# Second attention as one flat program per engine, with tiles turned by transposing DMA transfers

### What is the reference?

```python
kv = jnp.concatenate([xn @ Wkv, ln @ Wkv], axis=1)
kv = kv.reshape(b, n + m, 2, h, d)
k = kv[:, :, 0].transpose(0, 2, 1, 3)
v = kv[:, :, 1].transpose(0, 2, 1, 3)
qn = rmsnorm(q, qn_g) * scale
kn = rmsnorm(k, kn_g)
sim = jnp.einsum('bhid,bhjd->bhij', qn, kn)
...
attn = jax.nn.softmax(sim.astype(jnp.float32), axis=-1).astype(sim.dtype)
out = jnp.einsum('bhij,bhjd->bhid', attn, v)
out = out.transpose(0, 2, 1, 3).reshape(b, m, h * d)
return out @ Wout + bout
```

### Which lines change?

Each engine gets a list of its own (CYCLE), which is unrolled over the 16 units; each < says that an event runs one unit ahead, each > one unit behind. The transposes on TensorE and their copies on VectorE are replaced by transposing DMA transfers from the natural tile to the stack, issued by SyncE, six for a unit. They are counted on two semaphores, and each waits for the one two before it. The scratch banks serve k, q, v, o, m and a. The steps of the inverse root are events of their own. The order of the first unit is that of the cycle without what doesn't exist yet: its norms and low parts, which VectorE did, go to GpSimd. A few small loads share a semaphore.

```diff
-TURNED_BY = "V"
-ATTENDED_BY = "A"
-HALVES = 2 * PU * 2 * (KT // WIDE)
-ORDER = [
-    "r00 norm2 s00 L00 s01 P1 w0 tk0 norm3 hi2 k0 w1 n L01 hi3 low2 m s10 s11 dk0 tk1 r01 k1 a r10 r11 low3 dk1",
-    "norm4 s00 tk2 r00 hi4 w0 m P1 r01 s01 L00 a w1 tk3 norm5 hi5 L01 n k2 s10 s11 r10 tq0 r11 low4 tq1 dk2 low5",
-    "P1 L00 s00 k3 w0 s01 dk3 o q0 m do L01 s10 r00 w1 dq0 n r01 s11 r10 q1 v0 r11 dq1 dv0 root a",
-    "s00 P1 w0 a v1 L00 s01 m norm0 norm1 r00 dv1 s10 L01 w1 r01 hi0 r10 low0 hi1 low1 s11 v2 n dv2 v3 dv3 r11",
-]
-NEWTON = 3
...
+ROOT_STEPS = 12
...
+CYCLE = {
+    "PE": (
+        "a0> w4> r9 s0 k3<< r10 r11 s1 m1 w5> q0<< q1<< r12 w6> m2 r13 s2 s3 a1> r14 w7> v0< r15 s4 s5 s6 v1< v2< w0 w1 "
+        "s7 s8 a2> s9 a3> r0< s10 m3 v3< r1< r2< o0> s11 r3< w2 s12 s13 r4< r5< m0< s14 k0<<< r6< k1<<< s15 w3 k2<<< r7< "
+        "r8<"
+    ),
+    "ACT": (
+        "h15> k2<< f14> f15> a0> h0 k3<< m1 hi5< f0 q0<< q1<< m2 h1 h2 f1 h3 f2 f3 v0< a1> h4 h5 f4 f5 v1< v2< f6 h6 h7 "
+        "f7 a2> a3> hi0<< m3 h8 hi1<< hi2<< f8 h9 h10 v3< f9 f10 hi3<< f11 hi4<< h11 h12 h13 m0< f12 f13 k0<<< k1<<< h14"
+    ),
+    "DVE": (
+        "k1<< r8 r9 k2<< r10 r11 k3<< n2> L0 r12 q0<< q1<< root0<< root1<< r13 root2<< L1 root3<< root4<< n3> root5<< "
+        "root6<< v0< root7<< root8<< root9<< root10<< root11<< L2 L3 v1< v2< r14 r15 r0< r1< L4 n0 L5 r2< r3< v3< o0> r4< "
+        "r5< L6 r6< L7 k0<<< n1 r7<"
+    ),
+    "POOL": (
+        "low0< low1< low2< low3< P2> low4< norm5< low5< P3> P0 norm0<< norm1<< norm2<< P1 norm3<< norm4<<"
+    ),
+    "SP": (
+        "turn0< turn1< turn2< copy0< copy1< turn3< turn4< m1 m2 turn5< copy2< copy3< copy4< copy5< mask0< m3 m0<"
+    ),
+}
+OPENING = {
+}
+def word(text):
+    lag = text.count(">") - text.count("<")
+    text = text.strip("<>")
+    name = text.rstrip("0123456789")
+    return name, int(text[len(name):]), lag
+def program(engine):
+    first = []
+    for text in OPENING.get(engine, "").split():
+        event, unit = text.split(".")
+        first.append(word(event)[:2] + (int(unit),))
+    cycle = [word(text) for text in CYCLE[engine].split()]
+    out, seen = list(first), set(first)
+    for turn in range(min(lag for _, _, lag in cycle), UNITS + max(lag for _, _, lag in cycle)):
+        for name, i, lag in cycle:
+            u = turn - lag
+            if not 0 <= u < UNITS or (name, i, u) in seen:
+                continue
+            if name == "o" and u % 2 == 0:
+                continue
+            out.append((name, i, u))
...
-MISC = ("k", "q", "v", "tk", "tq", "o", "m", "a")
...
+MISC = ("k", "q", "v", "o", "m", "a")
...
+        def turned_at(u, j):
+            return 16 * (3 * u + j // 2 + 1)
...
+            def turn(u, j):
+                par = u % 2
+                stack, t = (k_stack[par], j) if j < KT else (q_stack[par], j - KT)
+                sp.wait_ge(low_done, 6 * u + j + 1)
+                if u >= 2:
+                    sp.wait_ge(scored, 16 * (u - 1))
+                if u or j >= 2:
+                    sp.wait_ge(turned[j % 2], turned_at(u, j) - 16)
+                sp.dma_start_transpose(stack[:, :, P * t:P * t + P], natural[:, j].rearrange("p h d -> p (h d)")).then_inc(turned[j % 2], 16)
+            def copy_high(u, j):
+                par = u % 2
+                sp.wait_ge(turned[j % 2], turned_at(u, j))
+                if u and j == 0:
+                    sp.wait_ge(rows_ready, 16 * (u - 1) + 1)
+                t = j if j < KT else j - KT
                 cols = slice(P * t, P * t + P)
-                if name == "tk":
+                if j < KT:
                     dma = sp.dma_start(k_high[par][0:D1, :, cols], k_stack[par][0:D1, :, cols])
                 else:
                     dma = sp.dma_start(q_high[par][0:D1, :, cols], q_stack[par][D1:P, :, cols])
                 dma.then_inc(high_in, 16)
...
-            def turn(event, use, u):
-                name, t, _ = event
-                j = t + (KT if name == "tq" else 0)
-                bank, ready = emptied(use)
-                pe.wait_ge(low_done, 6 * u + j + 1)
-                for h in range(HU):
-                    mm = pe.transpose(bank[:].bitcast(F16)[:, P * h:P * h + P], natural[:, j, h, :], ident16[:])
-                mm.then_inc(ready, 1)
...
+            def high(u, j):
+                act.wait_ge(normed, norms[("norm", j, u)])
+                if u:
+                    act.wait_ge(turned[j % 2], turned_at(u - 1, j))
...
-            def invert(u):
-                dve.wait_ge(summed_sq, 6 * (u + 1))
-                if not (isinstance(u, int) and u == 0):
-                    dve.wait_ge(normed, (6 + QT) * u)
-                chain.then(dve.tensor_scalar(sum_sq[:], sum_sq[:], 1e-16, None, ALU.max))
-                chain.then(dve.tensor_scalar(halved[:], sum_sq[:].bitcast(I32), 1, None, ALU.logical_shift_right))
-                chain.then(dve.tensor_scalar(inv[:].bitcast(I32), halved[:], -1.0, RSQRT_BITS, ALU.mult, ALU.add))
-                for i in range(NEWTON):
-                    chain.then(dve.tensor_tensor(newton[:], inv[:], inv[:], ALU.mult))
-                    chain.then(dve.scalar_tensor_tensor(out=newton[:], in0=newton[:], scalar=-0.5, in1=sum_sq[:], op0=ALU.mult, op1=ALU.mult))
-                    step = dve.scalar_tensor_tensor(out=inv[:], in0=newton[:], scalar=1.5, in1=inv[:], op0=ALU.add, op1=ALU.mult)
-                    if i < NEWTON - 1:
-                        chain.then(step)
-                step.then_inc(inv_done, 1)
+            def invert(u, n):
+                if n == 0:
+                    dve.wait_ge(summed_sq, 6 * (u + 1))
+                    ins = dve.tensor_scalar(sum_sq[:], sum_sq[:], 1e-16, None, ALU.max)
+                else:
+                    dve.wait_ge(keep["steps"], keep["steps_so_far"])
+                if n == 1:
+                    ins = dve.tensor_scalar(halved[:], sum_sq[:].bitcast(I32), 1, None, ALU.logical_shift_right)
+                elif n == 2:
+                    if u:
+                        dve.wait_ge(normed, norms[("norm", 5, u - 1)])
+                    ins = dve.tensor_scalar(inv[:].bitcast(I32), halved[:], -1.0, RSQRT_BITS, ALU.mult, ALU.add)
+                elif n > 2 and n % 3 == 0:
+                    ins = dve.tensor_tensor(newton[:], inv[:], inv[:], ALU.mult)
+                elif n > 2 and n % 3 == 1:
+                    ins = dve.scalar_tensor_tensor(out=newton[:], in0=newton[:], scalar=-0.5, in1=sum_sq[:], op0=ALU.mult, op1=ALU.mult)
+                elif n > 2:
+                    ins = dve.scalar_tensor_tensor(out=inv[:], in0=newton[:], scalar=1.5, in1=inv[:], op0=ALU.add, op1=ALU.mult)
+                if n == ROOT_STEPS - 1:
+                    ins.then_inc(inv_done, 1)
+                else:
+                    ins.then_inc(keep["steps"], 1)
+                    keep["steps_so_far"] += 1
...
-            def take_turned(event, use, par):
-                name, t, _ = event
-                bank, taken = filled(use)
-                stack = k_stack[par] if name == "tk" else q_stack[par]
-                dve.tensor_copy(stack[:, :, P * t:P * t + P].bitcast(F32), bank[:].rearrange("p (h t) -> p h t", h=HU)).then_inc(taken, 1)
...
```

More of the change, by code:

```diff
@@ L3 @@
+from collections import namedtuple
 from contextlib import ExitStack
@@ L925, in _ @@
                 mm.then_inc(parts_turned, 1)
[L926 removed]
+            pe.wait_ge(small_in, 48)
             pe.wait_ge(ctx_taken, 8)
@@ L1229, in _ @@
             low_latents(3)
-KQ = [("k", t) for t in range(KT)] + [("q", t) for t in range(QT)]
-ROWS_AHEAD = 2
+UNITS = 2 * B
+SBANKS = 3
+RBANKS = 2
 MBANKS = 2
 WIDE = 2
-SBANKS = 3
-RBANKS = 2
-LOWS = ("V", "P")
 PLACES = KT // WIDE
-TURNED_BY = "V"
-ATTENDED_BY = "A"
-HALVES = 2 * PU * 2 * (KT // WIDE)
-ORDER = [
[4 rows of a table removed]
-]
-NEWTON = 3
+ROOT_STEPS = 12
 RSQRT_BITS = float(0x5f3759df)
 VC1 = 2 * D1 + 2
[L1257 to L1289, removed]
-    return out
@@ L1326 @@
[L1326 to L1334, removed]
-    for event in events:
[L1336 to L1342, removed]
@@ L1345, in steps_of @@
[L1345 to L1376, removed]
@@ new lines, with misc_uses, counted @@
+MISC = ("k", "q", "v", "o", "m", "a")
+Use = namedtuple("Use", "bank ready before after")
+def misc_uses():
+    ready, taken, n, out = [0] * MBANKS, [0] * MBANKS, 0, {}
+    for event in program("PE"):
+        if event[0] in MISC:
+            bank = n % MBANKS
+            n, before = n + 1, taken[bank]
+            ready[bank] += 1
+            taken[bank] += 1
+            out[event] = Use(bank, ready[bank], before, taken[bank])
+    return out
+def counted(events, steps):
+    total, out = 0, {}
+    for event in events:
+        if event[0] in steps:
+            total += steps[event[0]](event)
+            out[event] = total
+    return out
@@ L1415, in attend_layer1 @@
         natural = sb("natural", [P, 6, HU, P], F16)
```

(197 more changed lines are left out.)

403 lines of the change are left out of this document (110 added, 293 removed).

### What does the profiler show before the change?

How to read it: one execution, slowest core, us unless ns; L and a number is a source line. 1 busy time by engine, 2 the same in 40 slices (tenths; PEclk the granted TensorE clock), 3 DMA queues, 4 the chain that set the end, 5 groups by cost and what they waited for, 6 DMA issues and landing times. The chain is left out here.

```text
span 1163.8 us, 26435 instructions
## 1 busy us (share of the span) xinstructions
PE 962.2 (83%) x9571; PEld 617.0 (53%) x9571; DVE 855.8 (74%) x2003; ACT 793.1 (68%) x1567; POOL 641.2 (55%) x572
## 2 busy tenths in 40 slices
PE   2699899557999965699988988998898888769885
PEld 1366666423444432266666666666666667644374
DVE  7778787457666677588888898888889887567731
ACT  2277887777545453599899898989989897743031
POOL 4145444432778843376678675667866566302425
PEclk9899999866999986799999999999999999969898
DMA  7411110040000001011111011111101111060150
GB/s 266 74 15 17 24 20 0 4 153 8 21 21 26 14 1 24 10 25 29 29 29 29 15 24 21 29 29 29 30 15 25 19 30 29 2 249 1 48 145 23
DMA packets 76241, 46.55 MB, mean 40 GB/s; under 512 B 55160, under 2 KB 73063, under 8 KB 75310
## 3 DMA queue, kind: packets, MB, share of 16 engines
q1 hardware_dynamic: 74696, 42.32, 15.3%
q0 software_dynamic: 1440, 2.82, 0.7%
HBM read 26.44 MB, written 8.77 MB: 30 GB/s over the span
## 5 line engine op out<-in xcount | busy, mean ns | idle before, releaser
L1551 POOL TENSOR_TENSOR e_p_lo<-e_probs,e_p_hi 128x1024 f16<-128x1024 f32 x64 | 136.4, 2132 | 119.8 <-ACT e_probs L1844 119.8
L1910 DVE TENSOR_REDUCE e_neg_max<-e_row_scores 128x1 f32<-128x512 f32 x256 | 167.2, 681 | 7.2 <-PE e_row_scores L1623 6.0
L1842 ACT ACTIVATE e_p_hi<-e_scores 128x512 f16<-128x512 f32 x256 | 152.6, 596 | 10.2 <-PE e_scores L1727 7.2
L1534 POOL TENSOR_TENSOR e_raw<-e_raw,e_inv 128x512 f32<-128x512 f32 x90 | 93.3, 1044 | 74.1 <-DVE e_inv L1882 74.1
L404 POOL TENSOR_TENSOR b_p_lo<-b_probs,b_p_hi 128x512 f16<-128x512 f32 x64 | 74.0, 1156 | 96.8 <-ACT b_probs L555 95.8
L1639 PE MATMUL e_mix<-e_v_cols,e_p_hi 128*128 128x65 f16 x1024 | 108.1, 193 | 21.1 <-POOL e_p_lo L1551 20.5
L1726 PE MATMUL e_scores<-e_q_stack,e_k_stack 128*128 128x256 f16 x512 | 124.1, 274 | 0.2 <-DMA e_q_high<-e_neg_rows 0.2
L1727 PE MATMUL e_scores<-e_q_high,e_k_high 128*128 128x256 f16 x512 | 123.7, 273 | 0.0
L1639 PEld LDWEIGHTS e_mix<-e_v_cols,e_p_hi 128*128 128x128 f16 x1024 | 95.1, 96 | 34.6 <-POOL e_p_lo L1551 31.4
L1623 PE MATMUL e_row_scores<-e_k_high,e_q_high 65*128 65x512 f16 x256 | 97.8, 389 | 17.3 <-DVE e_neg_max L1910 14.8
L797 POOL TENSOR_TENSOR c_h_lo<-c_hidden,c_h_hi 128x512 f16<-128x512 f32 x68 | 78.7, 1157 | 55.8 <-ACT c_h_hi L1003 54.7
(11 more groups left out here) (399 smaller groups left out, 2905.4 us busy)
## 6 DMA issues: line engine op xcount, KB each, us to landing
e_k_high<-e_k_stack SPq DMA_DIRECT2D x64, 128.0 KB, 2.6
e_q_high<-e_q_stack SPq DMA_DIRECT2D x32, 128.0 KB, 2.6
w<-in_w SPq DMA_DIRECT2D x2, 2048.0 KB, 10.3
c_w<-in_w SPq DMA_DIRECT2D x17, 192.0 KB, 2.4
placed_scratch<-in_no_rows SPq DMA_DIRECT2D x1, 2313.0 KB, 18.8
a_mask_q<-in_mask_q SPq DMA_DIRECT2D x4, 512.0 KB, 7.9
a_mask_k<-in_mask_k SPq DMA_DIRECT2D x1, 2048.0 KB, 14.4
parts_scratch<-a_parts SPq DMA_DIRECT2D x8, 256.0 KB, 2.4
```

The lines of the kernel that those rows point to most:

```text
L1534: nc.gpsimd.tensor_tensor(raw[par][:, j], raw[par][:, j], bc(inv[:, HU * j:HU * j + HU], (P, HU, D1), 2), ALU.mult).then_inc(normed, 1)
L1551: nc.gpsimd.tensor_tensor(p_lo[buf][i][:], probs[i][:], p_hi[buf][i][:], ALU.subtract).then_inc(lo_done[i], 1)
L1842: act.activation(p_hi[p % 2][i][:, at, :], scores[n % SBANKS][:], ACT.Exp).then_inc(exp_done, 1)
L1910: dve.tensor_reduce(neg_max[buf][:, 2 * i + qt:2 * i + qt + 1], row_scores[qt % RBANKS][:], AX.X, ALU.max, negate=True).then_inc(max_done, 1)
```

### What were the times without the change?

| what | value |
|---|---|
| time, median of 3 runs (lowest to highest) | 1162.92 us (1161.57 to 1164.26) |
| span of the profiled execution | 1163.8 us |
| PE busy | 962.2 us (83%) |
| VectorE (DVE) busy | 855.8 us (74%) |
| ScalarE (ACT) busy | 793.1 us (68%) |
| GpSimd (POOL) busy | 641.2 us (55%) |
| first instruction of the second attention | 437.4 us |
| first exponential of the second attention | 487.89 us |

### What was expected?

ScalarE, busy 30.0 us per unit, was taken as the bound after the change. From 1162.9 us, 39 us of shorter periods were subtracted and 2 us for the fill added: about 1126 us, range 1102 to 1172.

### What happened to the run time?

Change in run time: -4.2%.

The kernel took 1111.74 us (median; 1109.74 to 1117.66) against 1162.24 us before: a ratio of 0.9575, 95% interval 0.9547 to 0.9602, 50 us less.

A forecast was written before the change was run, and what follows sets the result against it.

The forecast's parts named there:

- Faster: Whole kernel: predicted 1126 us against 1162.9 before; faster given a chance of 0.78, within 0.2% 0.04, slower 0.18.
- the period: Steady pipeline of units: period falls from 33.85 to about 31.3 us, 2.5 us on some 15.5 units, 39 us.
- the fill: Start of the pipeline: unit 0's norms go to GpSimd and transposes add latency; nothing to 5 us charged.
- ScalarE, unchanged at 30.0 us per unit, becomes the bound: Steady units: ScalarE stays busy 30.0 us, is fed nearly without gaps and bounds a period of about 31.3 us.
- PE left with about 26.7 us, VectorE with 25.1: Busy time per steady unit after transposes leave PE (3.7 us of 30.4) and their evictions leave VectorE (4.1 of 29.2).
- PE's wait for the row maxima: Steady units before the change, 510 to 950 us: PE was said to wait 11.3 us for the row maxima.
- Six uses of the scratch banks fewer: Steady units: the two scratch banks carry six uses fewer per unit; no size given.
- The root no longer blocks VectorE: Steady units: the inverse root no longer blocks VectorE for twelve instructions in a row; no size given.
- Six transposes of about 5.2 us stay hidden: DMA per unit: six 256 KB transposes, at most two in flight, need about 16 us of a 31 us period.
- The rival, 14 us for a transpose and 1287 us in all: Six transposes in pairs need 42 us per unit, PE waits for row scores; slower overall had chance 0.18.

### Why was the prediction right, and where it was wrong?

**Main cause.** The tiles' turning left VectorE, PE and the two scratch banks, and each engine got an order that uses this; either half alone, as tried, is a loss. With the turns by DMA in the old common order the kernel took 1204.4 us, and with the new orders but the turns on PE and VectorE 1189.7, against 1162 before and 1111.7 with both. The new orders weren't fitted to turns on PE, so how much a fitted order alone would bring stays open. Within the new orders, VectorE's time and the bank uses are each worth about the whole gain: idle work of the turning's length on VectorE alone (4.0 us per unit) took it to 1167.1 us, six more bank uses per unit with hardly any work to 1156.4, and the transposes' work on PE alone to 1139.0. These losses, 55, 45 and 27 us, overlap: the turning put back whole cost 78 us. Waits that cover one another would explain this; no run shows it apart.

**Faster: right, by 50 us where 37 were forecast.** Forecast were 1126 us, measured 1111.74. The forecast was a sum of the period (the time of one unit in the steady part; 39 us saved over all units) and of the fill (0 to 5 us charged, 2 in the sum). Between the two profiles the units took 49.0 us less and the fill 3.7 us more. The remaining 7.1 us stood in no term; 4.0 of them lie in the expert layer behind, whose time varies from 136.0 to 141.2 us over ten profiles, and are as far as is known luck.

**ScalarE, unchanged at 30.0 us per unit, becomes the bound: wrong.** This is the step that failed. The period came to 30.59 us in place of 31.3, with ScalarE busy 28.3 us for the same number of instructions (806 in 13 units before, 808 in 13.1 after). Its busy time was no floor, since instructions without a gap overlap. The timeline of ScalarE after:

```profile
721.33 1.60 ACT L1697 ACTIVATE e_p_hi<-e_scores 128x512 f16<-128x512 f32 x3
```

Three of 0.59 us take 1.60 us, not 1.77. Added up one by one, ScalarE's instructions are as long as before, 34.4 us per unit against 34.5; they only overlap more. The period follows VectorE: 4.0 us of idle work per unit on it raised the period by 3.2 us, 3.7 us on PE only by 1.4. No run lengthened ScalarE, which is idle 2.3 us of a unit, or GpSimd, so whether one of them would hold the period up as well is not shown. The orders are chains across engines, and the engine with the most busy time need not be the one whose delay is passed on.

**PE left with about 26.7 us, VectorE with 25.1: nearly.** PE is busy 27.3 us per unit and VectorE 26.6; VectorE's 1.5 us more match the time that a step of the inverse root waits for GpSimd (last section). Of the 11.3 us that the prediction gave as PE's wait for the row maxima before, 8.8 were for them; 11.3 is all the idle time ahead of the row scores.

**Six uses of the scratch banks fewer: named, but not priced.** Given back nearly without work they cost 2.6 us per unit, of which some 0.7 us is, by estimate, the small copies' own time on VectorE (0.9 us, at 3.2 us of period for 4.0 of idle work); the whole gain is 3.3. Two banks are taken in turn, so each use ties PE's place in its order to the moment at which VectorE or ScalarE empties the bank two uses back.

**The root no longer blocks VectorE: right, and also unpriced.** With the twelve steps in one run again the kernel took 1138.8 us and the period was 1.0 us longer. PE then waited 2.1 us per unit, where it was 0.4, for a scratch bank that VectorE emptied only behind the run.

**Six transposes of about 5.2 us stay hidden: right in the new order for the tiles, with the size too large.** A transpose landed in 3.4 to 3.6 us, and PE waited 8.8 us in 12.75 units for the last copy. In the old order the same transfers were not hidden: PE waited 25.9 us in 10.7 units, and the period was 36.5 us. That the transfers must have an order that leaves them room was the condition that the sum took for granted. It also left out who else uses SyncE's list. The transfers of the row maxima stand in it behind transposes; one left 4.0 us after its data was ready, and PE waited 24.5 us in 12.75 units for them, 1.9 per unit, where it was 0.2 us in all before. What this costs the period isn't shown, since another place for these transfers wasn't tried.

**The rival, 14 us for a transpose and 1287 us in all:** not borne out by 3.4 us.

### What carries over to other kernels?

Where engines walk fixed lists and share a few banks, price a removed step by its time on each engine, by the bank use that goes with it, by the latency of what replaces it, and by what stands behind the replacement in its queue; then ask which engine's delay the others wait for. A part that frees time and a part that reorders may each lose alone and gain together, so a half that was tried and dropped is no verdict on the whole. To find what binds, give back one engine's time as idle work without dependences, look whether that work and the instructions beside it kept their lengths, and see whether the period follows.

### What did the runs show of the hardware that was not expected?

A short step on VectorE can wait for a long one on GpSimd inside its own duration, where no view of waits shows it. The timeline after, VectorE and GpSimd:

```profile
706.70 0.21 DVE L1762 SCALAR_TENSOR_TENSOR e_newton<-e_newton,e_sum_sq 128x48 f32<-128x48 f32 x1
...
706.99 2.14 POOL L1493 TENSOR_TENSOR e_p_lo<-e_probs,e_p_hi 128x1024 f16<-128x1024 f32 x1 [2.26 <-ACT e_probs L1709]
...
707.44 1.75 DVE L1764 SCALAR_TENSOR_TENSOR e_inv<-e_newton,e_inv 128x48 f32<-128x48 f32 x1
```

The step on 48 columns, 0.21 us as a rule, took 1.75 us and ended with GpSimd's subtraction. Before, its longest was 210 ns. After, with the steps spread among other events, one of three in each unit falls into such a subtraction: 13 of 39 between 510 and 900 us, each ending 0.05 to 0.07 us after GpSimd's instruction. The mean of the 39 is 723 ns, so VectorE, the engine that the period follows, loses about 1.5 us per unit. With the twelve steps in one run, and with idle reductions added on VectorE, none of them was longer than usual between these times, so it hangs on where the step falls. The Trainium skill, SBUF — State Buffer, section "Who interferes with whom", states that a VectorE instruction with two SBUF inputs contends with a GpSimd instruction that reads SBUF, and that this contention is an exclusive lock. The trace agrees: this step has two SBUF inputs, and so had idle products of 128x512 tiles given to VectorE, which took up to 2.62 us in place of 0.68, while idle reductions with one SBUF input kept a mean of 677 ns.

Transposing transfers of 256 KB land hardly later (3.4 us) than plain copies of half the size beside them (3.0 us).
